# A state space stage with the states' products from x and a swapped copy, the skip term as an output product, and sums taken from the residual

## What was changed

Three things change in the state space stage. The products of B and C take 64 x 64 weights: the first state from x, the second from a copy of x with the two images exchanged (made by DMA), written to the opposite halves of PSUM, so that the four quadrants of the array are used. The other 128 x 128 products become two 64 x 64 ones. The skip term leaves VectorE: GpSimd multiplies x by silu(z) ahead of the half-turns, the output weights are multiplied by D, and TensorE adds that product in the same PSUM bank ahead of the gated one. The sum of the new x comes from the residual's instruction on VectorE, in place of a Copy with accumulation on ScalarE. TensorE's loop over the pairs is written out, and the fills with -1 for a later stage move from VectorE to GpSimd.

```diff
 
         XS = RA
         ZS = RB[:, 0:PAIRS * L].rearrange("p (a n) -> p a n", a=PAIRS)
+        XZ = R[:, 4 * L:10 * L].bitcast(F32).rearrange("p (a n) -> p a n", a=PAIRS - 2)
+        SWAPPED = R[:, 0:4 * L].bitcast(F32).rearrange("p (a n) -> p a n", a=4)
+        XZLAST = WS.bitcast(F32)
+        WOD = mat("winx")
+
+        def gate(p):
+            return TMP[:, (4 + p % 4) * L:(5 + p % 4) * L] if p < PAIRS - 2 else XZLAST[:, p - PAIRS + 2, :]
+
         TMP = RB[:, PAIRS * L:2 * PAIRS * L]
         G = [TMP[:, b * L:(b + 1) * L] for b in range(2)]
         AC = [TMP[:, (2 + b) * L:(3 + b) * L] for b in range(2)]
...
                 front = planes[p][0:PAD].rearrange("(a n) o -> a (n o)", a=1)
                 sp.dma_start(front, ZEROS[0:1, :]).then_inc(s["cleared"], 16)
                 sp.dma_start(plane_of(p)[:, KEPT:PLANE], ZEROS[:, :]).then_inc(s["cleared"], 16)
+
+            def swapped(p):
+
+                sp.wait_ge(s["silux_done"], p + 1)
+                need(sp, s["c_mm"], 2 * p - 6)
+                need(sp, s["b_mm"], 2 * p - 6)
+                for src, other in ((OF_A, OF_B), (OF_B, OF_A)):
+                    sp.dma_start(SWAPPED[other, p % 4, :], XS[src, p, :]).then_inc(xs_in[p % 4], 16)
+
+            sp.wait_ge(s["cleared"], 2 * 16 * PAIRS)
+            swapped(0)
+            for p in range(PAIRS - 2):
+                sp.wait_ge(s["xs_z"], p + 1)
+                sp.dma_start(XZ[:, p, :], gate(p)).then_inc(xz_in[p % 4], 16)
+                if 0 < p < 4:
+                    swapped(p)
+            for p in range(4, PAIRS):
+                swapped(p)
 
             def stacked(q, b):
                 need(sp, s["t_mm"], 32 * q - 64)
...
                     i.then_inc(s["wout_done"], 1)
                 else:
                     link(i)
+            v.wait_ge(s["wout_done"], 1)
+            v.wait_ge(s["xz_mm"], 2 * PAIRS)
+            v.tensor_scalar(WOD, mat("wout"), col("dpar"), None, ALU.mult).then_inc(s["wod_done"], 1)
             v.wait_ge(s["prelu_in"], 6 * 16)
             link(v.tensor_scalar(OMA, A12, -1.0, 1.0, ALU.mult, ALU.add))
             link(v.tensor_tensor(AB, A12, B12, ALU.mult))
...
                 v.wait_ge(s["c_mm"], n + 1)
                 v.tensor_tensor(tAB[h], PS[:, 3:5, :], tBB[h], ALU.mult).then_inc(s["c_read"], 1)
 
-            def skip(p, h):
-                n = 2 * p + h
-                v.wait_ge(s["c_read"], n + 1)
-                v.scalar_tensor_tensor(tA[h][0], half(XS, p, h), col("dpar"), tA[h][0], ALU.mult, ALU.add)\
-                    .then_inc(s["hc_done"], 1)
-
             def norm(p, h):
                 n = 2 * p + h
                 v.wait_ge(s["r_done"], n + 1)
...
             def residual0(p, h):
                 n = 2 * p + h
                 v.wait_ge(s["normed0"], n + 1)
-                v.scalar_tensor_tensor(half(X, p, h), product(p, h), col("lng"), half(X, p, h), ALU.mult, ALU.add)\
-                    .then_inc(s["blk0_done"], 1)
+                if isinstance(p, int):
+                    total = XSUM[:, p, h, 0:1]
+                else:
+                    total = XSUM[:, bass.ds(p, 1), h, 0:1].rearrange("p a k -> p (a k)")
+                v.scalar_tensor_tensor(half(X, p, h), product(p, h), col("lng"), half(X, p, h), ALU.mult, ALU.add,
+                                       accum_out=total).then_inc(s["blk0_done"], 1)
 
             def output_last():
 
-                v.wait_ge(s["hc_done"], 2 * PAIRS)
+                v.wait_ge(s["c_read"], 2 * PAIRS)
                 v.wait_ge(s["o_mm"], 2 * PAIRS - 2)
                 link(v.tensor_tensor(tY[1], tA[1][0], tA[1][1], ALU.add))
                 v.tensor_tensor(tY[1], tY[1], half(ZS, PAIRS - 1, 1), ALU.mult).then_inc(s["y_last"], 1)
...
             norm(PAIRS - 1, 1)
             residual0(PAIRS - 1, 1)
             v.wait_ge(s["sums_done"], 2 * PAIRS)
+            link(v.tensor_scalar(XSUM[:, :, :, 0], XSUM[:, :, :, 0], 1.0 / L, None, ALU.mult))
             v.tensor_tensor(MV, XSUM[:, :, 0, :], XSUM[:, :, 1, :], ALU.add).then_inc(s["stat_ready"], 1)
             coefs_var(GN1)
             coefs_shift(GN1)
...
             def sums0(p, h):
 
                 a.wait_ge(s["blk0_done"], 2 * p + h + 1)
-                for k, (dead, func) in enumerate(((XS, ACT.Copy), (ZS, ACT.Square))):
-                    if isinstance(p, int):
-                        total = XSUM[:, p, h, k:k + 1]
-                    else:
-                        total = XSUM[:, bass.ds(p, 1), h, k:k + 1].rearrange("p a k -> p (a k)")
-                    i = act(half(dead, p, h), half(X, p, h), func, scale=(1.0 / L, 1.0 / 32)[k], accum_out=total)
+                if isinstance(p, int):
+                    total = XSUM[:, p, h, 1:2]
+                else:
+                    total = XSUM[:, bass.ds(p, 1), h, 1:2].rearrange("p a k -> p (a k)")
+                i = act(half(ZS, p, h), half(X, p, h), ACT.Square, scale=1.0 / 32, accum_out=total)
                 i.then_inc(s["sums_done"], 1)
 
             def turn(p, h, lead=True, lag=True):
...
             soft_parts(0, 1)
             soft(0, 1)
             soft_log(0, 1)
+            for k in range(4):
+                a.wait_ge(xz_in[k], 16 * len(range(k, PAIRS - 2, 4)))
             grow(0, 0)
             turn(0, 0, lag=False)
             turn(0, 1)
...
 
             def output(p, h):
                 n = 2 * p + h
-                g.wait_ge(s["hc_done"], n + 1)
+                g.wait_ge(s["c_read"], n + 1)
                 need(g, s["o_mm"], n - 1)
                 link(g.tensor_tensor(tY[h], tA[h][0], tA[h][1], ALU.add))
                 g.tensor_tensor(tY[h], tY[h], half(ZS, p, h), ALU.mult).then_inc(s["y_done"], 1)
 
+            def gated(p):
+
+                g.wait_ge(s["silux_done"], p + 1)
+                g.wait_ge(s["siluz_done"], p + 1)
+                if 4 <= p < PAIRS - 2:
+                    g.wait_ge(xz_in[p % 4], 16)
+                g.tensor_tensor(gate(p), XS[:, p, :], ZS[:, p, :], ALU.mult).then_inc(s["xs_z"], 1)
+
+            for p in range(PAIRS - 2):
+                gated(p)
             g.wait_ge(s["silux_done"], PAIRS)
             g.wait_ge(s["siluz_done"], PAIRS)
             soft(0, 0)
             soft(0, 1)
+            gated(PAIRS - 2)
+            gated(PAIRS - 1)
             output(0, 0)
             soft(1, 0)
             output(0, 1)
...
             t.wait_ge(s["setup_done"], 1)
             t.wait_ge(s["silux_done"], 1)
 
+            def images(to, weights, data, start=True, stop=True):
+
+                for of in (OF_A, OF_B):
+                    i = mm(to[of, :], weights[of, of], data[of, :], start=start, stop=stop)
+                return i
+
             def dt(p, h):
                 n = 2 * p + h
                 need(t, s["dt_read"], n)
-                mm(bank(7), WDT[:, :], half(XS, p, h)).then_inc(s["dt_mm"], 1)
+                images(bank(7), WDT, half(XS, p, h)).then_inc(s["dt_mm"], 1)
 
             def states(p, h, o):
 
                 n = 2 * p + h
                 need(t, s["c_read" if o else "scan_done"], n)
-                for j in range(STATE):
-                    i = mm(bank(1 + 2 * o + j), mat("bc%d" % (2 * o + j)), half(XS, p, h))
+                t.wait_ge(xs_in[p % 4], 32 * (p // 4 + 1))
+                first, second = [mat("bc%d" % (2 * o + j)) for j in range(STATE)]
+                images(bank(1 + 2 * o), first, half(XS, p, h))
+                for of, other in ((OF_A, OF_B), (OF_B, OF_A)):
+                    i = mm(bank(2 + 2 * o)[other, :], second[of, of], SWAPPED[of, p % 4, h * HALF:(h + 1) * HALF])
                 i.then_inc(s["c_mm" if o else "b_mm"], 1)
 
             def project_out(p, h):
                 n = 2 * p + h
-                if isinstance(p, int) and (p, h) == (PAIRS - 1, 1):
-                    t.wait_ge(s["y_last"], 1)
+                if (p, h) == (PAIRS - 1, 1):
                     t.wait_ge(s["dt_read"], 2 * PAIRS)
                 else:
+                    need(t, s["blk0_done"], n)
+                if p < PAIRS - 2:
+                    xz = half(XZ, p, h)
+                else:
+                    t.wait_ge(s["xs_z"], PAIRS)
+                    xz = XZLAST[:, p - PAIRS + 2, h * HALF:(h + 1) * HALF]
+                images(product(p, h), WOD, xz, stop=False)
+                if (p, h) == (PAIRS - 1, 1):
+                    t.wait_ge(s["y_last"], 1)
+                else:
                     t.wait_ge(s["y_done"], n + 1)
-                    need(t, s["blk0_done"], n)
-                mm(product(p, h), mat("wout"), tY[h]).then_inc(s["o_mm"], 1)
+                images(product(p, h), mat("wout"), tY[h], start=False).then_inc(s["o_mm"], 1)
 
             def variance(p, h):
                 n = 2 * p + h
                 t.wait_ge(s["sq_done"], n + 1)
                 need(t, s["r_done"], n)
-                mm(bank(6), mat("mean64"), tQ[h]).then_inc(s["v_mm"], 1)
```

(26 more changed lines are left out.)

## What the kernel has to compute

```
def _mamba_forward(x, W_in, conv_w, conv_b, W_xproj, W_dt, b_dt, A_log, D_param, W_out):
    xs, z = jnp.split(jnp.einsum('bld,ed->ble', x, W_in), 2, axis=-1)
    ...
    dbl = jnp.einsum('bld,ed->ble', xs, W_xproj)
    dt = dbl[..., :DT_RANK]
    Bm = dbl[..., DT_RANK:DT_RANK + D_STATE]
    Cm = dbl[..., DT_RANK + D_STATE:]
    dt = jax.nn.softplus(jnp.einsum('blr,dr->bld', dt, W_dt) + b_dt)
    deltaA = jnp.exp(dt[..., None] * -jnp.exp(A_log))
    deltaBx = dt[..., None] * Bm[:, :, None, :] * xs[..., None]
    def step(hst, inp):                  # scan over the 1024 positions
        dA, dBx, Ct = inp
        hst = dA * hst + dBx
        return (hst, jnp.einsum('bdn,bn->bd', hst, Ct))
    ...
    y = ys + xs * D_param
    y = y * jax.nn.silu(z)
    return jnp.einsum('bld,od->blo', y, W_out)

x = x + layernorm(_mamba_forward(_gn(x), ...)) * ln_g + ln_b
x = x + block1(_gn(x))                   # needs mean and variance of the new x
x = x + block2(_gn(x))
x = x + block3(_gn(x))
```

## Baseline

| | before |
|---|---|
| median time | 685.36 us |
| profiled execution's own time | 686.06 us |
| its span in the trace | 684.2 us |
| TensorE busy | 604.8 us (88%) |
| VectorE busy | 516.2 us (75%) |
| ScalarE busy | 376.6 us (55%) |
| GpSimd busy | 396.4 us (58%) |
| granted TensorE clock, mean | 0.962 |

### Its profile

One profiled execution on the slowest core, in us unless ns is written; L12 is line 12 of the kernel. 1 busy time (PEld: TensorE's weight loads), 2 busy tenths in 40 slices (PEclk: granted clock), 3 DMA queues, 4 the chain that ended last, 5 costly groups with the idle time before them and its releaser, 6 DMA issues.

```text
span 684.2 us, 8110 instructions
## 1 busy us (share of the span) xinstructions
PE 604.8 (88%) x2616; PEld 240.1 (35%) x2616; DVE 516.2 (75%) x837; ACT 376.6 (55%) x668; POOL 396.4 (58%) x252
## 2 busy tenths in 40 slices
PE   3695888888779997999989999999999799988967
PEld 1332333322263331233434434344444344422322
DVE  6986899999954555788858878787887878838623
ACT  2378689998652250317466584756658346554400
POOL 3453777888702050203977959598795855982131
PEclk9898999999999997999999999999999989988999
DMA  9840000000006553331204021040401201446195
GB/s 333 341 193 0 1 0 0 0 0 0 0 1 160 129 138 85 85 73 27 66 1 92 1 59 34 1 93 1 92 1 39 55 0 62 174 150 223 37 384 223
DMA packets 20803, 57.44 MB, mean 84 GB/s; under 512 B 5144, under 2 KB 5272, under 8 KB 19608
## 3 DMA queue, kind: packets, MB, share of 16 engines
q1 hardware_dynamic: 16880, 42.61, 20.2%
q0 software_dynamic: 2304, 8.79, 3.7%
q10 hardware_dynamic: 1584, 5.59, 3.1%
HBM read 14.62 MB, written 21.57 MB: 53 GB/s over the span
## 4 chain that ended last, share of the span: by engine, by line
PE 58%; DVE 20%; issue 7%; ACT 5%; POOL 4%; DMA 4%; SPq 1%; DVEq 0%; POOLq 0%; ACTq 0%
PE PS L1697 16%; PE PS L1684 10%; PE PS L1662 9%; PE PS L1573 5%; DVE RB L484 3%; DMA R<-planes,IDX 3%; PE PS L1582 2%; PE PS L1800 2%; DVE SM L700 2%; PE PS L1651 2%; PE PS L1716 2%; DVE RB L560 2%; DVE SM L464 2%; DVE RB L567 1%; DVE PS L552 1%
## 5 line engine op out<-in xcount | busy, mean ns | idle before, releaser
L700 DVE TENSOR_REDUCE SM<-PS 128x1 f32<-128x512 f32 x256 | 165.1, 684 | 63.8 <-PE PS L1662 63.4
L1146 ACT ACTIVATE RB<-PS 128x512 f32<-128x512 f32 x256 | 138.8, 594 | 94.1 <-PE PS L1684 92.8
L1379 POOL TENSOR_TENSOR RB<-RB 128x1024 f32<-128x1024 f32 x60 | 141.1, 2371 | 11.9 <-DVE RB L729 10.3
L1684 PE MATMUL PS<-R 98*128 98x512 f32 x256 | 97.4, 461 | 7.5 <-ACT RB L1146 7.5
L1662 PE MATMUL PS<-R 96*128 96x512 f32 x256 | 89.1, 420 | 12.1 <-DVE SM L700 6.0
L1697 PE MATMUL PS<-RB 128*64 128x512 f32 x320 | 88.9, 639 | 0.0
L1684 PEld LDWEIGHTS PS<-R 98*128 98x128 f32 x256 | 39.8, 193 | 93.6 <-ACT RB L1146 53.1
L1500 PE MATMUL PS<-RA,W 128*128 (+1 forms) x128 | 62.8, 635 | 8.8 <-DVE RB L560 5.4
L1662 PEld LDWEIGHTS PS<-R 96*128 96x128 f32 x256 | 48.8, 193 | 48.3 <-DVE SM L700 23.7
L1379 POOL TENSOR_TENSOR EX<-EX,RB 128x1024 f32<-128x1024 f32 x24 | 56.4, 2370 | 7.2 <-ACT RB L1146 6.6
L1697 PE MATMUL PS<-RB,RA 128*64 128x512 f32 x192 | 53.5, 637 | 0.0
(11 more groups left out here) (183 smaller groups left out, 968.3 us busy)
## 6 DMA issues: line engine op xcount, KB each, us to landing
R<-WS SPq DMA_DIRECT2D x72, 128.0 KB, 2.4
planes<-R SPq DMA_DIRECT2D x8, 1089.0 KB
planes<-RA SPq DMA_DIRECT2D x7, 1023.5 KB, 3.9
X<-x SPq DMA_DIRECT2D x8, 512.0 KB, 7.2
RB<-RB SPq DMA_DIRECT2D x32, 128.0 KB, 4.0
RB<-RB ACTq DMA_DIRECT2D x14, 280.5 KB, 4.2
out<-X SPq DMA_DIRECT2D x7, 512.0 KB, 8.7
R<-R SPq DMA_DIRECT2D x20, 128.0 KB, 2.5
```

Of the source, the lines that this page charges most:

```text
L700: v.tensor_reduce(MX[:, par, tile, h:h + 1], bank(2 + h), AX.X, ALU.max)\
L1146: act(slot[:, h * HALF:(h + 1) * HALF], bank(4 + h), ACT.Exp).then_inc(s["p_ready"], 1)
L1379: i = g.tensor_tensor(out, out, PT[j % SLOTS][par], ALU.add)
L1684: mm(bank(4 + h), stack(b, par, 1)[0:98, j * P:(j + 1) * P], stack(b, par, 0)[0:98, h * HALF:(h + 1) * HALF]).then_inc(s["t_mm"], 1)
```

## Forecast, written ahead of the run

It took a loop of waits through the single product bank, lengthened to 8.2 us per half-turn, as the bound. 685.4 us + 4 (half-turns) + 2 (GpSimd's start) - 2 (end) gave about 689.5 us, range 682 to 697.

## On the chip

New time over old: 1.0080, so slower.

The changed kernel takes 691.89 us (median of 4 runs, 689.55 to 692.79) against 685.17 us before: ratio 1.0080, interval 1.0050 to 1.0109, slower. The 685.17 us are the median of four runs of the kernel before, three of them those of the 685.36 us above. The prediction was 689.5 us with a range of 682 to 697.

The account below looks back on a forecast made before the run.

Parts of the forecast that it names:

- a loop of waits: State space stage: norm, residual freeing the only product bank, output product, square, next norm; put at 7.3 us before the change.
- VectorE's own turn: VectorE's work per half-turn, 7.86 us before; losing the skip's 0.75 us looked like a 12 us gain, which wasn't expected.
- The loop's length: Norm to next norm in the state space stage: 7.3 us plus about 0.9 for the skip's output product, so 8.2 us.
- the further 0.4 us kept open: Up to 0.4 us more per half-turn if the two quadrants of a product don't fully overlap.
- The square to the next norm: From the square's start (139.32) to the next norm (143.73), 4.41 us, said to be set by ScalarE's order of work.
- The steady term: State space half-turns: +0.3 us each over 14 of them, about +4 us.
- GpSimd's two late products: GpSimd gates two whole pairs ahead of its first output, 5 us, of which some 2 us should be seen.
- The end: End of the state space stage: the last skip and the last Copy go, about -2 us.
- The rival: Skip's product hides in TensorE's wait for GpSimd; half-turn about 7.4 us, time about 678 us; faster by over 0.3%: 0.20.
- The sum: Whole kernel: 685.4 + 4 + 2 - 2, about 689.5 us.

## Looking back

### Why the prediction was right, and where its sizes were off

**The cause.** It was forecast that the skip's output product would lengthen a loop of waits, which nearly set the pace already, past VectorE's own turn, so that the work taken from VectorE would give nothing. The runs show it. The kernel is slower because moving the skip term costs more than it frees, in two places.

The first is the loop. From the norm over the residual, which frees the only product bank, to the skip's product it is 1.78 us; the skip's product takes 0.91, the gated product up to ScalarE's square 1.08, and from the square to the next norm it is 4.29: together 8.06 us after the change. The steady half-turn went from 7.89 to 8.11 us, +2.35 us over 11 of them. With the skip's product left out, and everything else kept, the half-turn took 7.49 us and the kernel 0.9961 of the time before; so 11 half-turns lose 6.8 us to this product, and a gain becomes a loss. With that product issued twice the half-turn took 8.96 us.

The second is GpSimd's new products of x and silu(z), ahead of the steady half-turns: +2.08 and +1.88 us, together more than the steady +2.35.

With the skip put back on VectorE, which removes both, and the other parts kept, the kernel took 0.9956 of the time before, where the changed one took 1.0080. So the move of the skip costs the time; the rest of the change does not.

**The loop's length.** Forecast: 8.2 us. Measured: 8.06. The skip's product was put at 0.9 us and cost 0.91; its two quadrants overlapped, so that the further 0.4 us kept open did not come. One part was missing: the accumulation in the residual, which costs 0.12 us per half-turn (7.98 without it). The square to the next norm was put at 4.41 us, "set by ScalarE's order of work". That was the row of a half-turn in which ScalarE had been done 0.15 us earlier, at 143.58, and the norm at 143.73 followed VectorE's own work; after the change, where the norm does wait for ScalarE, it is 4.29.

```profile
142.95 0.63 ACT L1014 ACTIVATE EX<-EX 128x512 f32<-128x512 f32 x1
```

**The steady term.** Forecast +0.3 us over 14 half-turns, +4 us. Measured +0.21 us over 11, +2.35 us. The loop came out 0.1 us shorter, and the 7.86 us taken for before was a mean over all fifteen, the shorter last one (6.94) among them, while the steady ones were 7.89.

**GpSimd's two late products.** Forecast: some 2 us of their 5 us (4.67 measured) are seen. The 2 was not worked out from anything, so that it was met is luck. Measured: first to fourth half-turn +1.88 us, and 1.90 us less when they were put between later half-turns.

**A missed term.** GpSimd's earlier products, which run beside the filter stage, had no term in the forecast; GpSimd had been idle there before. They hold up two instructions of VectorE, a cast of 2.13 us instead of 0.22 and a tensor_scalar of 1.81 us instead of 0.25; with 0.2 us for the weights' product with D, and after the 1.6 us that VectorE used to wait there, 2.08 us remain. In a kernel without these products the stretch was again as long as before, 3.98 us.

**The end.** Forecast -2 us, since the last skip and the last Copy go; measured -0.25 and -1.13, together -1.4 us.

**The rival.** That the skip's product would hide in TensorE's wait for GpSimd (about 678 us) failed: before, the wait for GpSimd outlasted the residual by 0.9 us at most (the residual ended at 145.29 us, the product began at 146.16), and with the skip gone from VectorE, GpSimd starts earlier against the residual: it ended at 133.35 us where the residual ended at 133.79. In the changed kernel TensorE waited for the residual 16.9 us in 12 half-turns (93 to 183 us) and not once for GpSimd.

**The sum.** The missed 2.1 us and the too large steady term nearly cancelled by luck, so the total was closer than its parts. The span grew by 4.8 us; the medians differ by 6.7 us, with 3.4 to 7.5 us as the interval. The terms are read from one trace each and account for the 4.8.

**Still open.** Why the kernel with the skip on VectorE gave 0.9956 and not about 1.000, where its stage is only 0.3 us shorter than before.

### What to carry to other kernels

When two engines' orders of work are almost equally long, follow each loop of waits around once before taking work from the busiest engine: here a loop of about 7.3 us (an estimate from rows of the trace before) ran beside VectorE's turn of 7.89 us, and 0.9 us added to it made it the limit. Work moved to an engine with idle time was not free here, because it could not start before the event that ended that idle time: the extra product into the single bank had to wait until the residual released the bank. Look also at what runs beside "free" work of GpSimd: a cast and a tensor_scalar of VectorE, 0.2 us each, waited here up to 1.9 us for the end of GpSimd's instruction.

### What the runs showed of the hardware

**Quadrants in one bank.** A product as two 64x64 quadrant matmuls of 512 columns in float32 (4 instructions) took 1.08 us, and the next one began 0.91 us after it; the 128x128 product (2 instructions) had taken 1.12 us. The two quadrants on the diagonal ran side by side, so the split neither won nor lost time. The Trainium skill, in "TensorEngine Tiling (Array Packing)", section "Tiling Modes", says that different tiles can run matmuls in parallel; the trace agrees.

The products of two states over all four quadrants are where the split paid. After the change, the two of C:

```profile
130.59 0.65 PE L1538 MATMUL PS<-RA,W 64*64 64x512 f32 x2 [0.17 <-DVE RB L595]
130.61 0.65 PE L1554 MATMUL PS<-R,W 64*64 64x512 f32 x2
...
131.07 0.60 PE L1538 MATMUL PS<-RA,W 64*64 64x512 f32 x2
131.09 0.59 PE L1554 MATMUL PS<-R,W 64*64 64x512 f32 x2
```

Before, the four of B and C together:

```profile
141.11 3.70 PE L1500 MATMUL PS<-RA,W 128*128 x8
```

Two states' products took 1.09 us, as long as one product over the diagonal alone, against 1.85 us before (3.70 / 2). This work is not in the loop, and it gave next to no time here: the stage of the kernel with the skip on VectorE, which keeps it, is 0.3 us shorter than before.

**The clock.** In some kernels with less work on TensorE its granted clock fell in single stretches of the half-turns; before the change it was 1.00 throughout 94 to 183 us. In the kernel with two gates moved it was 0.57 over 182 to 186 us, after 8 us at 1.00 in which TensorE was busy 4.97 us, and the two products there took 1.70 and 1.92 us, near the level of 1.2 GHz, instead of 1.08 and 1.02; that half-turn was 1.46 us longer. The same stretch of the changed kernel was at 1.00, after 5.03 us busy in 8. Why the one fell and the other didn't isn't known. In the kernel without the accumulation it was 0.65 over 184 to 188 us, and that half-turn was 1.26 us longer. So two small gains (0.12 us per half-turn without the accumulation, 1.90 us with the gates moved) were nearly lost to such a fall. It costs this only where TensorE is in the loop that sets the pace: with the skip on VectorE the clock was 0.57 to 0.60 in three stretches of 4 us between 108 and 160 us, and every steady half-turn took 7.92 to 7.98 us.

**The start.** The cast behind the last filter tap began between 55.05 and 57.36 us in the traces, whatever was changed. Stretches were therefore measured between instructions, not from the span's start.
